# VectorE normalizes one pair further ahead in the x W stage of a graph and product-key attention kernel

## The chip, the cores and the metric

The kernel runs on one core of a Trainium2 chip. A core has five engines that run side by side and wait for each other through semaphores: TensorE (PE: matmuls and transposes), VectorE (DVE), ScalarE (ACT), GpSimd (POOL) and SyncE (SP, which issues DMA transfers here). The metric is the device time of one launch in microseconds (us); the time before is the median of three runs.

## What is computed

x has 3327 rows of 128 numbers and is worked on in 26 tiles of 128 rows. The first part is a graph attention over an adjacency matrix, the second a product-key attention with eight heads:

```python
x = x + gnn(layernorm(x), adj, W, a)
#   Wh = h @ W;  e = leaky_relu(Wh @ a1 + (Wh @ a2).T);  softmax over the neighbours;  elu(att @ Wh)
x = x + ffn(layernorm(x), Wq_pk, pk_keys, Wq, keys_table, values_table, Wo)
#   per head: top 16 of product keys, 16 gathered rows of keys and values per token,
#   softmax mix of them, causal attention, projection by Wo
```

The change lies in the first line only, where every tile of x is normalized, turned and multiplied with W ("x W").

## The kernel before

The kernel writes out one instruction stream for each engine and orders the streams by semaphores. Every engine takes its own stream in order. It goes through these stages:

1. A start: loads of x, W and the first adjacency rows (SyncE), mean and variance of all tiles (VectorE, lines 937 to 944).
2. The x W stage. The 26 tiles are taken as 13 pairs, in a loop of two pairs a turn (`pairs`), and each buffer is there for even and for odd pairs (`b`). For pair u:
   - VectorE normalizes both tiles into `hn[:, b]` (line 933, called from `norm_pair`, lines 952 to 956). It waits for `normT_ready` first, which ScalarE raises when it has emptied pair u-2. This semaphore starts at 2.
   - PE turns both tiles into the bank `psT[b]` (`turn_pair`, lines 460 to 465).
   - ScalarE copies the turned tiles into `hTs[:, b]` (line 684; its copies are recorded on line 660) and raises `normT_ready`.
   - PE multiplies them with W into `psS[b]` (line 473) and with the second vector of a into `psG[b]`, which is psO or psQ (line 475), and raises `wh_ps`. It waits for the turned tiles and for both banks to be free. In PE's stream the turn of pair u stands in front of the products of pair u-1.
   - VectorE copies the products with W from `psS[b]` into `Whx` (`wh_out`, line 949) and raises `wh_ready`; ScalarE copies the others into `wh2` (line 689, on record on line 660).
   In VectorE's stream the order is: normalize pair u, copy the products of pair u-1, normalize pair u+1, and so on.
3. 26 graph rows (masks and maxima on VectorE from line 974 on, exponentials on ScalarE, turns on line 497 and products on line 514 on PE). The first three are done alone; the others go beside the first two heads of the second part.
4. Eight heads of product-key attention over 26 tiles. For each tile VectorE finds the 16 rows, GpSimd gathers them from a table (line 435), VectorE mixes them (lines 1163 and 1166), and PE and ScalarE do the attention.

The diff touches only VectorE's stream in stage 2.

Of the kernel before, what the change touches and what calls it, by code (L numbers as in the profile page):

```python
# [5 lines left out]
def gat_then_product_key_attention(nc, x, adj, W, WT, a, wqpkT, keysT, Wq, kv_table, Wo, out):  # L6
# [15 lines left out]
    NT = -(-N // P)  # L22
# [29 lines left out]
    with ctx:  # L52
# [6 lines left out]
        def sem(name):  # L59
            return ctx.enter_context(nc.semaphore(name))  # L60
# [89 lines left out]
        hn = prT[:, :, 2 * P:4 * P].rearrange("p b (q d) -> p b q d", d=D)  # L150
# [36 lines left out]
        norm_ready, normT_ps, normT_ready = sem("norm_ready"), sem("normT_ps"), sem("normT_ready")  # L187
# [22 lines left out]
        def held(eng, name):  # L210


            eng.sem_inc(tick[name], 1)

        def pairs(eng, body, start):


            if (NT // 2 - start) % 2:
                body(start, start % 2)
                start += 1  # L220
            with eng.Fori(0, (NT // 2 - start) // 2) as r:
                for k in range(2):
                    body(r * 2 + (start + k), (start + k) % 2)
# [677 lines left out]
        def _(dve):  # L901
# [30 lines left out]
            def normalize(i, to):  # L932
                return v.tensor_scalar(to, xs[:, bass.ds(i, 1), :].rearrange("p o d -> p (o d)"),
                                       mv[:, bass.ds(i, 1), 0:1].rearrange("p o d -> p (o d)"),
                                       rstd[:, bass.ds(i, 1)], ALU.subtract, ALU.mult)
# [10 lines left out]
            def wh_out(u, b):  # L946
                dve.wait_ge(wh_ps, u + 1)
                held(dve, "dve")
                v.tensor_copy(Whx[:, bass.ds(u * 2, 2), :].rearrange("p o d -> p (o d)"), psS[b][:, 0:2 * (D + 1)])\
                    .then_inc(wh_ready, 1)  # L950

            def norm_pair(u, b):

                dve.wait_ge(normT_ready, u + 1)
                normalize(u * 2, hn[:, b, 0, :])
                normalize(u * 2 + 1, hn[:, b, 1, :]).then_inc(norm_ready, 1)
                wh_out(u - 1, 1 - b)

            normalize(0, hn[:, 0, 0, :])
            normalize(1, hn[:, 0, 1, :]).then_inc(norm_ready, 1)  # L960
            pairs(dve, norm_pair, 1)
            wh_out(NT // 2 - 1, (NT // 2 - 1) % 2)


# [308 lines left out]
```

## Time and profile before

| | |
|---|---|
| median of 3 runs | 4403.48 us (4402.01 to 4405.15) |
| the profiled execution, its own time | 4403.85 us |
| span of its trace | 4402.0 us |
| PE busy | 2735.7 us (62%) |
| VectorE busy | 3426.3 us (78%) |
| ScalarE busy | 1907.3 us (43%) |
| GpSimd busy | 3224.9 us (73%) |

Times in the rows count from the start of the span. The x W stage lies at 19.6 to 68.1 us. PE's matmuls are pipelined, and their ends are modelled; starts are read more safely than ends. PEld is PE's loading of weights, which overlaps its matmuls. PEclk, the granted clock of TensorE, is a share of full speed (1.00 is 2.4 GHz, 0.50 is 1.2 GHz).

### The profile page before, as it was taken

The numbers are of one execution on the slowest core, as the hardware profiler recorded it, in microseconds if no ns is written. First come the engines' busy times: TensorE is split into PE (matmuls) and PEld (weight loads), VectorE is DVE, ScalarE is ACT, GpSimd is POOL, SyncE is SP. The second block draws the span as 40 slices with busy tenths as digits, with TensorE's granted clock in tenths as the row PEclk, the third lists the DMA queues.
The fourth block names the chain that finished last, engine by engine and source line by source line (L and its number), as shares of the span: only waits on it lengthen the run. The fifth ranks groups of instructions, "written<-read, shape, count | busy, mean of one in ns | idle before, by whom it ended". The sixth has DMA issues, their size and how long they took to land.

```text
span 4402.0 us, 54871 instructions
## 1 busy us (share of the span) xinstructions
PE 2735.7 (62%) x14056; PEld 2029.5 (46%) x14056; DVE 3426.3 (78%) x12526; ACT 1907.3 (43%) x4419; POOL 3224.9 (73%) x3340
## 2 busy tenths in 40 slices
PE   5555667788874567545674567735675456745577
PEld 3444545566652455334452345523554244533455
DVE  5888899999876777777786777767777677877775
ACT  3444556677652345323452234522454234522345
POOL 0777777777777777777777777777777777777774
PEclk9667889999996789777896688957898678966789
DMA  3455545454333333333333333333333333333332
GB/s 84 119 139 133 141 133 143 130 140 131 107 107 105 106 106 106 107 106 106 106 107 106 105 106 106 108 105 106 106 106 108 106 106 106 106 108 109 109 109 74
DMA packets 173879, 490.07 MB, mean 111 GB/s; under 512 B 55117, under 2 KB 62923, under 8 KB 170219
## 3 DMA queue, kind: packets, MB, share of 16 engines
q0 software_dynamic: 159744, 436.42, 34.9%
q1 hardware_dynamic: 13802, 49.92, 4.5%
q8 instruction: 123, 2.02, 0.2%
q14 instruction: 210, 1.72, 0.1%
HBM read 484.42 MB, written 1.70 MB: 110 GB/s over the span
## 4 chain that ended last, share of the span: by engine, by line
POOL 51%; issue 20%; DVE 13%; PE 8%; DMA 4%; ACT 4%; SPq 0%; POOLq 0%; DVEq 0%; ACTq 0%
POOL gath L435 51%; DVE psV L1166 4%; DMA gath<-in_kv_table,rowi 4%; PE psO L575 2%; DVE rneg L1204 2%; PE psS L597 2%; PE psO L514 1%; PE psT L556 1%; ACT short L818 1%; ACT prT L660 1%; DVE part L1093 1%; ACT short L660 1%; PE psT L497 1%; ACT srow L720 1%; DVE srow L981 1%
## 5 line engine op out<-in xcount | busy, mean ns | idle before, releaser
L435 POOL DMA_INDIRECT gath<-in_kv_table,rowi x3328 | 3223.3, 969 | 1137.5 <-issue 996.9
L1166 DVE SCALAR_TENSOR_TENSOR psV<-gath,wmix,psV 128x256 f32<-128x256 f32 x2912 | 1396.2, 479 | 556.1 <-DMA gath<-in_kv_table,rowi 534.0
L575 PE MATMUL psO<-vals,prT 128*128 128x128 f32 x5616 | 942.3, 324 | 906.5 <-ACT prT L660 905.8
L575 PEld LDWEIGHTS psO<-vals,prT 128*128 128x128 f32 x5616 | 852.0, 233 | 975.9 <-ACT prT L660 915.1
L597 PE MATMUL psS<-keys,qT 128*128 128x512 f32 (+3 forms) x1568 | 824.6, 672 | 148.8 <-ACT keys L660 133.1
L660 ACT ACTIVATE prT<-psT 128x512 f32<-128x512 f32 (+3 forms) x979 | 514.4, 547 | 491.2 <-PE psT L556 391.2
L597 PEld LDWEIGHTS psS<-keys,qT 128*128 128x128 f32 x1568 | 297.8, 219 | 595.4 <-issue 240.5
L660 ACT ACTIVATE srow<-psS 128x512 f32<-128x512 f32 (+2 forms) x628 | 342.7, 553 | 410.5 <-PE psS L597 345.2
L556 PE MATMUL psT<-ident,srow 128*128 128x128 f32 x2256 | 373.2, 299 | 0.0
L760 ACT ACTIVATE fexp<-fin,fneg 128x16 f32<-128x16 f32 x208 | 63.5, 305 | 691.3 <-DVE fneg L1065 691.3
L1204 DVE TENSOR_REDUCE rneg<-srow 128x1 f32<-128x3072 f32 (+25 forms) x162 | 324.6, 2004 | 31.1 <-ACT srow L660 31.1
L1163 DVE TENSOR_SCALAR psV<-gath,wmix 128x256 f32<-128x256 f32 x208 | 101.4, 488 | 278.1 <-DMA gath<-in_kv_table,rowi 249.2
L556 PEld LDWEIGHTS psT<-ident,srow 128*128 128x128 f32 x2256 | 303.9, 158 | 0.0
L828 ACT ACTIVATE srow<-srow,rneg 128x3072 f32<-128x3072 f32 (+25 forms) x162 | 287.0, 1771 | 1.5 <-DVE rneg L1204 1.3
L583 PE MATMUL psQ<-ident,kvm 128*128 128x128 f32 x208 | 69.3, 333 | 338.2 <-DVE kvm L1166 337.2
L855 ACT ACTIVATE oS<-psO,rrec 128x128 f32<-128x128 f32 x208 | 76.2, 366 | 343.9 <-PE psO L575 243.8
L514 PE MATMUL psO<-Whx,prT 128*128 128x128 f32 x1352 | 194.7, 292 | 9.5 <-ACT prT L660 9.5
L583 PEld LDWEIGHTS psQ<-ident,kvm 128*128 128x128 f32 x208 | 32.0, 154 | 365.5 <-issue 364.5
L550 PE MATMUL psY<-wo_now,oT 128*128 128x128 f32 x416 | 111.6, 353 | 137.6 <-ACT oT L660 128.6
L514 PEld LDWEIGHTS psO<-Whx,prT 128*128 128x128 f32 x1352 | 179.3, 207 | 16.4 <-issue 16.1
L660 ACT ACTIVATE sims<-psS 128x256 f32<-128x256 f32 x205 | 78.7, 384 | 183.1 <-PE psS L525 183.1
L550 PEld LDWEIGHTS psY<-wo_now,oT 128*128 128x128 f32 x416 | 68.7, 207 | 182.4 <-ACT oT L660 172.8
(152 smaller groups left out, 4142.4 us busy)
## 6 DMA issues: line engine op xcount, KB each, us to landing
gath<-in_kv_table,rowi POOLq DMA_INDIRECT x3328
srow<-in_adj SPq DMA_DIRECT2D x24, 1455.6 KB, 9.2
srow<-in_adj SPq DMA_DIRECT2D x23, 207.9 KB, 10.5
out_x<-xs SPq DMA_DIRECT2D x25, 64.0 KB
keys<-in_adj SPq DMA_DIRECT2D x1, 1455.6 KB, 14.9
vals<-in_adj SPq DMA_DIRECT2D x1, 1455.6 KB
wq_now<-in_Wq SPq DMA_DIRECT2D x8, 64.0 KB, 2.4
wo_now<-in_Wo SPq DMA_DIRECT2D x8, 64.0 KB, 1.9
```

Source lines behind the costliest of these rows:

```text
L435: pool.indirect_dma_start(gath[:, q, k, :], None, kv_table, bass.IndirectOffsetOnAxis(ap=rowi[:, q, k:k + 1], axis=0))\
L514: one = mm(psO[:, 0:D], prT[:, n % 2, b * P:(b + 1) * P], Whx[:, j, 0:D], start=(j == 0), stop=(j == NT - 1))
L550: mm(ps_y, oT[:, :], wo_now[:, own(first, i), :], start=True, stop=True).then_inc(y_ps, 1)
L556: one = tr(psT[turn_parity(first, i, c)][:, b * P:(b + 1) * P], scores_of(first, i)[:, (c * C + b) * P:(c * C + b + 1) * P], ident[:, :])
L575: one = mm(psO[:, 0:D], prT[:, turn_parity(first, i, c), b * P:(b + 1) * P], vals[:, own(first, i), j, :], start=(j == 0), stop=(j == tile ...
L583: tr(ps_k, kvm[:, i % 2, 0:D], ident[:, :]).then_inc(k_ps, 1)
L597: one = mm(score_bank(first, i, c)[:, 0:w], qT[:, :], keys[:, own(first, i), c * CH:c * CH + w], start=True, stop=not diagonal)
L660: return nc.scalar.activation(dst, src, ACT.Copy)
L828: nc.scalar.activation(s[:, 0:w], s[:, 0:w], ACT.Exp, bias=rneg[:, 1 - q:2 - q], accum_out=rsum[:, 1 - q, 0:1])\
L1163: done[0] = step(v.tensor_scalar(dst, gath[:, q, 0, :], wmix[:, q, 0:1], None, ALU.mult))
L1166: one = v.scalar_tensor_tensor(dst, gath[:, q, k, :], wmix[:, q, k:k + 1], kv_sum, ALU.mult, ALU.add)
L1204: v.tensor_reduce(rneg[:, 1 - q:2 - q], scores_of(first, i - 1)[:, 0:(tile(first, i - 1) + 1) * P], AX.X, ALU.max, negate=True).then_inc(r ...
```

## The change

VectorE's order in the x W stage becomes: normalize pair u, copy the products of pair u-2. The pairs 0 and 1 are normalized ahead of the loop, which begins with pair 2, and the copies of the last two pairs follow behind it. Both pairs ahead of the loop now go through the wait for `normT_ready` too. The other engines' streams stay as they are.

```diff
-            def norm_pair(u, b):
-
+            def normalize_pair(u, b):
                 dve.wait_ge(normT_ready, u + 1)
                 normalize(u * 2, hn[:, b, 0, :])
                 normalize(u * 2 + 1, hn[:, b, 1, :]).then_inc(norm_ready, 1)
-                wh_out(u - 1, 1 - b)
-
-            normalize(0, hn[:, 0, 0, :])
-            normalize(1, hn[:, 0, 1, :]).then_inc(norm_ready, 1)
-            pairs(dve, norm_pair, 1)
+
+            def norm_pair(u, b):
+
+                normalize_pair(u, b)
+                wh_out(u - 2, b)
+
+            normalize_pair(0, 0)
+            normalize_pair(1, 1)
+            pairs(dve, norm_pair, 2)
+            wh_out(NT // 2 - 2, (NT // 2 - 2) % 2)
             wh_out(NT // 2 - 1, (NT // 2 - 1) % 2)
```

## Rows read from the trace of the kernel before

**Rows 1.** The page's costliest groups: busy, mean ns; idle before, mostly from.

```profile
L435 POOL DMA_INDIRECT gath<-in_kv_table,rowi x3328 | 3223.3, 969 | 1137.5 <-issue 996.9
```

**Rows 2.** Busy time by stretch: stretch, length, engines' busy time, clock, DMA.

```profile
core 0: us, PE busy (x) PEld busy (x) DVE busy (x) ACT busy (x) POOL busy (x), PEclk, DMA share, GB/s
...
19.60:68.10 48.50, 31.41 (x104) 21.94 (x104) 13.08 (x40) 9.99 (x26) 0.00 (x0) 1.00 0.30 71
68.10:110.40 42.30, 21.68 (x118) 19.13 (x119) 38.15 (x86) 26.22 (x44) 0.00 (x0) 0.84 0.17 41
110.40:1100.00 989.60, 670.02 (x3925) 517.68 (x3924) 911.85 (x3052) 585.77 (x1374) 759.88 (x722) 0.84 0.50 134
```

**Rows 3.** Waits in the x W stage: who, for whom, total us, times, longest.

```profile
DVE Whx L949 <- PE psO L475: 17.9, 7, 3.2
DVE Whx L949 <- PE psQ L475: 16.2, 6, 2.7
```

**Rows 4.** One turn of the stage in time: start, duration, engine, line, operation, [idle].

```profile
59.02 0.61 DVE L933 TENSOR_SCALAR prT<-xs,mv,rstd 128x128 f32 x2 [0.24 <-issue]
...
59.69 0.48 PE L464 MATMUL psT<-ident,prT 128*128 128x128 f32 x1 [1.58 <-DVE prT L933]
...
60.17 1.07 PE L473 MATMUL psS<-Wsb,prT 128*128 128x129 f32 x4
60.41 0.38 ACT L660 ACTIVATE prT<-psT 128x256 f32<-128x256 f32 x1 [1.72 <-PE psT L465]
...
61.03 1.06 PE L475 MATMUL psO<-prT,oS 128*128 128x256 f32 x2
...
62.35 0.43 DVE L949 COPY Whx<-psS 128x258 f32 x1 [2.72 <-PE psO L475]
62.71 0.61 DVE L933 TENSOR_SCALAR prT<-xs,mv,rstd 128x128 f32 x2
```

**Rows 5.** The same view at the start of the stage.

```profile
21.00 0.38 ACT L660 ACTIVATE prT<-psT 128x256 f32<-128x256 f32 x1 [1.94 <-PE psT L465]
...
21.62 1.20 PE L473 MATMUL psS<-Wsb,prT 128*128 128x129 f32 x4
...
22.61 1.06 PE L475 MATMUL psO<-prT,oS 128*128 128x256 f32 x2
...
24.98 0.48 PE L464 MATMUL psT<-ident,prT 128*128 128x128 f32 x1 [1.30 <-DVE prT L933]
```

**Rows 6.** The same view at the end of the stage.

```profile
63.38 0.47 PE L464 MATMUL psT<-ident,prT 128*128 128x128 f32 x1 [1.29 <-DVE prT L933]
...
66.43 1.06 PE L475 MATMUL psO<-prT,oS 128*128 128x256 f32 x2
...
68.24 1.89 DVE L974 TENSOR_SCALAR srow<-srow 128x3327 f32<-128x3327 int32 x1
```

**Rows 7.** PE alone in order of time, in three of the graph rows.

```profile
125.34 1.06 PE L497 MATMUL psT<-ident,vals 128*128 128x128 f32 x4
...
127.33 0.60 PE L497 MATMUL psT<-ident,vals 128*128 128x128 f32 x4
127.77 1.06 PE L514 MATMUL psO<-Whx,prT 128*128 128x128 f32 x8
...
186.66 1.94 PE L497 MATMUL psT<-ident,srow 128*128 128x128 f32 x8 [5.79 <-ACT srow L720]
...
226.14 1.94 PE L497 MATMUL psT<-ident,srow 128*128 128x128 f32 x8 [4.36 <-issue]
```

**Rows 8.** PE alone by stretch: stretch, length, busy, granted clock, DMA share, GB/s.

```profile
126.00:127.00 1.00, 1.00 (x7) 0.65 0.47 131
...
191.00:192.00 1.00, 1.00 (x9) 0.72 0.44 131
...
232.00:233.00 1.00, 1.00 (x9) 0.74 0.43 131
```

**Rows 9.** Busy time by stretch, columns as in rows 2, two further stretches.

```profile
36.00:40.00 4.00, 2.40 (x8) 1.66 (x8) 1.27 (x5) 0.77 (x2) 0.00 (x0) 1.00 0.00 0
1700.00:1800.00 100.00, 71.89 (x447) 52.83 (x444) 81.59 (x288) 53.97 (x107) 75.62 (x80) 1.00 0.37 107
```

## The prediction

> **What bounds the kernel now.** I read the page first, from the end. GpSimd's gathers (line 435) are 3223.3 us of work and 996.9 us of gaps that wait for nothing but the issue of the next one [rows 1]: 4220.2 us in all. None of them runs before 110.40 us [rows 2], and from there to the end of the span are 4402.0 - 110.4 = 4291.6 us. So from its first gather on GpSimd stands still for only some 71 us. VectorE is nearly as full up to 1100 us: 911.85 of 989.60 us [rows 2]. Both begin behind a serial start-up, so what the start-up loses or wins should come out at the end nearly one for one.
>
> The change lies in that start-up, in the stage from 19.60 to 68.10 us that forms x W. There no engine is full: PE 31.41 us, VectorE 13.08 us, ScalarE 9.99 us of 48.50 us [rows 2]. The waits of this stage say why: VectorE waited 17.9 + 16.2 = 34.1 us in front of its copy of the products (line 949), each of 13 times for the last of PE's products, line 475 [rows 3]. One turn of the loop in order of time shows the circle [rows 4]: VectorE normalizes two tiles (59.02 to 59.63), PE turns them from 59.69, does the products of the pair before from 60.17 and 61.03, VectorE copies these at 62.35, and normalizes the next pair only behind this copy, at 62.71. PE then waits for that. The circle is 62.71 - 59.02 = 3.69 us. From the turn of pair 2 (24.98) [rows 5] to the turn of pair 12 (63.38) [rows 6] are 38.40 us, 3.84 us a pair; every second pair carries about 0.30 us more (2 x 3.84 - 3.69 = 3.99), which shows as 0.24 us of idle time put down to issue [rows 4]: the branch of VectorE's loop.
>
> **The change, part by part.** No operation is added or taken away: 26 normalizations and 13 copies stay. Two waits (pairs 0 and 1) are added; the semaphore starts at 2, so they let through at once, and nothing queued behind them waits. VectorE's loop makes 5 turns instead of 6 and one body is written out: 0.30 us of branch less at most, inside the sum below. No DMA and no queue but VectorE's is moved.
>
> What moves is the normalization of pair u: today VectorE does it behind the copy of pair u-2, with the change in front of that copy and behind that of pair u-3. Its own wait is for ScalarE to have emptied pair u-2 (line 684), 0.38 us begun right behind PE's turn [rows 4], so it ends long before the products of u-2 do. Queued behind that wait are the copy of u-2, then PE, which needs the copy two pairs later, and ScalarE by way of PE. The circle normalize - turn - products - copy - normalize is now passed once for two pairs instead of once for one.
>
> *At the present pace of PE.* PE's share of a pair is 0.48 us from first turn to first product (59.69 to 60.17), 0.86 us for the four at line 473 (60.17 to 61.03) and as much for the two at line 475, which are twice as wide: 2.20 us, and 1.06 - 0.86 = 0.20 us until the last result is out [rows 4]. The circle asks for 3.69 or 3.99 us for two pairs, PE for 2 x 2.20 = 4.40 us. So PE becomes the bound, with 0.4 to 0.7 us to spare, and works without a gap.
> Start: pair 0 is emptied at 21.00 + 0.38 = 21.38, so pair 2 is normalized 0.61 us later, by about 22.05; PE is at the products of pair 0 from 21.62, at line 475 from 22.61 [rows 5], and free 0.86 us behind that, at 23.47. Pair 2 is turned then, instead of at 24.98. Ten pairs at 2.20 us put pair 12 at 45.47. From there to the end it was 66.43 + 1.06 - 63.38 = 4.11 us [rows 6], so 49.6 instead of 67.49: 17.9 us gained.
>
> *PE's clock.* The column of the granted clock says 1.00 in this stage [rows 2], but it holds that value from the start of the records. The durations say otherwise: four products took 1.07 us [rows 4], as four turns did at 125.34 (1.06 us), while at 127.33 four took 0.60 us [rows 7]; the granted clock rose from 0.50 to 1.00 between them [rows 8]. So the stage runs at 1.2 GHz. Between 100 and 240 us there are five stretches in which PE starts at 0.50 and works without a gap; in all five the clock rose while they lasted. The shortest delay is 186.66 to 191.56, 4.9 us, the longest 226.14 to 232.52, 6.4 us [rows 7, 8] (0.72 over a microsecond means a rise at 0.56 of it, 0.74 at 0.52). In the stage of before PE had a gap of over 1 us in each pair and stayed slow. With the change its work is unbroken from 21.62, so I expect the rise at 26.5 to 28.0, and take 27.2.
> Behind it four 128-wide operations take 0.44 us (127.33 to 127.77) against 0.86, a factor of 0.51: a pair 1.12 us, and 0.60 - 0.44 = 0.16 us for the last result. The circle of two pairs loses (2.20 + 0.20) - (1.12 + 0.16) = 1.12 us: 3.99 - 1.12 = 2.87 us where it holds the branch, once in two pairs. That is more than PE's 2.24, so VectorE's circle bounds again, with 1.43 us a pair. Whether the clock stays up with such gaps: from 1700 to 1800 us PE stood idle for 28 of 100 us and the clock was 1.00 throughout [rows 9]; here it would stand for 0.31 of each 1.43 us.
> Pair 3 is turned at 25.67, pair 4 at 27.5 (at 27.2 us, 0.67 us of slow work are left, now 0.34). Eight pairs at 1.43 us: pair 12 at 38.9. The tail shrinks to (4.11 - 0.20) x 0.51 + 0.16 = 2.2 us: 41.1 instead of 67.49, **26.4 us gained**.
>
> The trace of before cannot show the pace behind the rise, so both bounds: not faster than PE alone, 1.12 us a pair, 8 x 0.31 = 2.5 us more gain (28.9); not slower than without a rise (17.9). I take 1.43, as every part of that circle is a row; PE's sequencer may add to it when the waits between turn and products are no longer covered by slow work.
>
> A rule on the branch: my rows give VectorE's loop 0.30 us a turn. The Trainium skill, "Advanced Engine Details and Errata", section Control Flow Timing, gives about 51 ns for a plain and 108 ns for a comparing branch, 0.16 us together; by an estimate from these the circle would be 2.73 us and the gain about 0.6 us larger. I keep the row.
>
> **Behind the stage.** VectorE goes on with line 974 at 68.24, 0.75 us behind the last product [rows 6]; it needs the first rows of adj. All transfers of the start had landed before 36 us (DMA share 0.00 from 36 to 40 us) [rows 9], ahead of 41.9: nothing is late there, and a margin of 5 us remains. If that cover failed, only the overhang would be lost. PE then idles until ScalarE has the exponentials of the first row, as before, so the first graph row starts at the slow clock as it does now. SP's later loads hang on PE's turns and move along.
>
> **The rivals.**
> 1. *The clock does not rise.* For it: it stayed low in this stage. Against it: the five stretches. 4403.85 - 17.9 = 4386.0.
> 2. *The circle stays one pair long*: the normalization ahead of the copy is itself held until the products are done, so nothing is gained. For it: VectorE keeps its order, and a held normalization holds the copy behind it. (The Trainium skill, "TensorE: Matmul & The Clock Gate", section "Architectural detail: the array is 16× 32×32, not 1× 128×128", says the same: ACT and DVE are strict FIFO.) Against it: what it waits for is ScalarE's emptying of pair u-2, a turn earlier. 4403.9.
> 3. *The gain is eaten behind the stage* by VectorE or GpSimd waiting for something that did not move. I find nothing such but the first transfers, which have landed. Between 4390 and 4404, say 4398.
> 4. *Slower: row loads collide with gathers.* The loads of the 23 adj rows behind the first three go beside the gathers. If they meet them at a worse moment, VectorE waits at line 1166. To eat 26.4 us and 9 more, each must cost 35/23 = 1.5 us more than now; at 3 us each it would be 69 - 26.4 = 43 us slower, 4446. Against it: loads and gathers both hang on the chain that moves as a whole, so their order should stay.
>
> **How the numbers follow.** The profiled execution has a span of 4402.0 us and took 4403.85, 0.4 above the median of 4403.48. Forecast: 4403.85 - 26.4 = 4377.5. Chances: forecast 0.62, rival 1 0.20, rival 2 0.06, rival 3 0.07, rival 4 0.05. The range takes in the faster bound (4403.85 - 28.9 = 4375) and rival 1 (4386.0), each with about 2 us for the spread of runs: 4373 to 4388; outside it are 0.18. What can be told from no change is 0.2%, 8.8 us: faster is below 4394.7. Forecast, rival 1 and about half of rival 3 lie there (0.86); the rest of 3 and rival 2 are no change (0.09); rival 4 is slower (0.05).
>
> **What would show it.** Starts of line 464 first 2.20 us apart, then about 1.43; durations at line 473 halving near 27 us; VectorE's waits in front of line 949 down from 34.1 us to a few; line 974 at about 42 us, the first gather at about 84 us, and every later landmark earlier by the same amount. Durations that stay at 1.07 us mean rival 1; starts still 3.84 apart, rival 2; an early first gather with a late end, rival 3 or 4, told apart by line 1166's wait for gathers. I would be wrong if PE, without a gap by this arithmetic, has gaps after all, or if the last gather is not tied to the first.

## The result, and the profile after

| | before | after |
|---|---|---|
| median of 4 runs | 4402.74 us | 4377.77 us (4375.72 to 4380.52) |
| the profiled execution, its own time | 4403.85 us | 4377.84 us |
| span of its trace | 4402.0 us | 4376.0 us |
| first gather | 110.46 us | 83.92 us |

The ratio is 0.994, with a 95% interval of 0.9927 to 0.9952: 25.0 us less between the medians, 26.0 us between the profiled executions. Timed once more beside the experiments, on another occasion, the changed kernel gave 0.9934 (0.9921 to 0.9948), 29.9 us between the medians. The forecast was 4377.5 us, 26.4 us less.

GpSimd's gathers (the page's costliest groups of the changed kernel; columns and row of before in [rows 1]):

```profile
L435 POOL DMA_INDIRECT gath<-in_kv_table,rowi x3328 | 3224.4, 969 | 1111.3 <-issue 995.9
```

The work and the gaps for issue are what they were (3223.3 and 996.9 us). What fell is the idle time in front, by 26.2 us. Busy time by stretch (columns and stretches of before in [rows 2]):

```profile
19.60:42.00 22.40, 18.33 (x104) 14.02 (x104) 13.52 (x41) 9.82 (x27) 0.00 (x0) 1.00 0.61 147
42.00:84.00 42.00, 21.82 (x119) 19.27 (x120) 37.73 (x85) 25.88 (x45) 0.08 (x1) 0.67 0.16 41
84.00:1073.60 989.60, 670.37 (x3922) 518.91 (x3920) 910.24 (x3050) 584.15 (x1372) 758.75 (x721) 0.83 0.50 134
```

The same 104 matmul records of the x W stage now lie in 22.40 us instead of 48.50, and take 18.33 us of PE instead of 31.41. The two stretches behind it, cut to about the lengths of before, hold the same work: only the first stage changed.

The 0.67 in the clock column of the second one, against 0.84 before, is no difference in the work: the record of before says 1.00 up to its first change near 96 us, that of now up to 45.6 us. The first graph row begins at the low clock in both, as forecast: eight turns took 1.94 us at 79.92 before and at 53.38 now.

The waits in the x W stage (who, for whom, total, times, longest; before in [rows 3]):

```profile
DVE Whx L949 <- PE psO L475: 5.2, 6, 1.8
...
DVE Whx L949 <- PE psQ L475: 1.5, 3, 0.7
```

34.1 us of waiting in front of the copy have become 6.7. The stage in order of time, from the products behind the turn of pair 2 (before in [rows 4 to 6]):

```profile
24.28 1.01 PE L473 MATMUL psS<-Wsb,prT 128*128 128x129 f32 x4
...
25.13 0.60 PE L475 MATMUL psQ<-prT,oS 128*128 128x256 f32 x2
...
33.82 0.61 DVE L933 TENSOR_SCALAR prT<-xs,mv,rstd 128x128 f32 x2 [0.23 <-ACT prT L660]
...
36.16 0.43 DVE L949 COPY Whx<-psS 128x258 f32 x1 [0.76 <-PE psO L475]
...
36.81 0.61 DVE L933 TENSOR_SCALAR prT<-xs,mv,rstd 128x128 f32 x2 [0.23 <-ACT prT L660]
...
37.48 0.33 PE L464 MATMUL psT<-ident,prT 128*128 128x128 f32 x1 [0.49 <-DVE prT L933]
...
37.77 0.68 PE L473 MATMUL psS<-Wsb,prT 128*128 128x129 f32 x4
...
38.29 0.60 PE L475 MATMUL psO<-prT,oS 128*128 128x256 f32 x2
38.73 0.27 PE L464 MATMUL psT<-ident,prT 128*128 128x128 f32 x1
...
40.35 0.60 PE L475 MATMUL psO<-prT,oS 128*128 128x256 f32 x2
...
41.70 1.89 DVE L978 TENSOR_SCALAR srow<-srow 128x3327 f32<-128x3327 int32 x1
```

There are two things to see. PE's four products at line 473 take 1.01 us at 24.28, and the 0.60 us of the next two at line 475, 25.13, are the pace of the high clock: it rose near 25.1 us. And two pairs now share one circle, from the normalization at 33.82 to that at 36.81, 2.99 us. (Line 978 is line 974 of before, moved by the four lines that the change adds.)

### The profile page after: what moved, and what is told of

Same layout as the page of the kernel before. It is cut to its first block, busy times and chain, and to the rows that moved or that the text cites. A ratio compares the mean times of both kernels' runs of the same rounds, so it can differ in the third digit from the quotient of the medians.

```text
span 4376.0 us, 54862 instructions
## 1 busy us (share of the span) xinstructions
PE 2735.9 (63%) x14056; PEld 2029.9 (46%) x14056; DVE 3425.2 (78%) x12526; ACT 1907.1 (44%) x4419; POOL 3226.0 (74%) x3340
## 4 chain that ended last, share of the span: by engine, by line
POOL 52%; issue 20%; DVE 13%; PE 7%; DMA 4%; ACT 3%; POOLq 0%; SPq 0%; DVEq 0%; ACTq 0%
POOL gath L435 52%; DVE psV L1170 4%; DMA gath<-in_kv_table,rowi 4%; DVE rneg L1208 2%; PE psO L575 2%; PE psS L597 1%; PE psO L514 1%; ACT short L818 1%; DVE part L1097 1%; ACT short L660 1%; PE psT L556 1%; ACT prT L660 1%; PE psT L497 1%; DVE srow L985 0%; ACT srow L720 0%
## 5 line engine op out<-in xcount | busy, mean ns | idle before, releaser
L1208 DVE TENSOR_REDUCE rneg<-srow 128x1 f32<-128x3072 f32 (+25 forms) x162 | 324.7, 2005 | 26.9 <-ACT srow L660 26.9
```

The source lines that it names most:

```text
L1208: v.tensor_reduce(rneg[:, 1 - q:2 - q], scores_of(first, i - 1)[:, 0:(tile(first, i - 1) + 1) * P], AX.X, ALU.max, negate=True).then_inc(r ...
```

## The experiments

**The clock without the new order.** In the kernel before, PE turns a constant tile six times in the gap ahead of each pair (all but the first), into a bank that nobody reads in this stage.

```diff
             def norm_pair(u, b):
+                for _ in range(6):
+                    tr(psY[:, 0:P], ident[:, :], ident[:, :])
                 turn_pair(u, b)
```

> VectorE's order is that of the kernel before. PE does six extra turns of a constant tile into a bank that nobody reads, ahead of its wait for each normalized pair, in the gap of 1.3 to 1.5 us that it has there. Theory (two shares: the longer circle, and the clock that rises because PE has no gap): the clock rises in the stage though the order is the old one, and the one-pair circle shrinks from 3.84 to about 2.7 us a pair; some 10 pairs at 1.1 us less and a shorter tail make about 11.5 us, 4391. Rival A (the whole gain of the change is the clock): 4378. Rival B (the clock is worth nothing while the circle is one pair long, or does not rise): 4402.7, starts of the turns still 3.84 us apart.

4395.24 against 4406.51 us of the kernel before on the same chip: 11.3 us less, ratio 0.9974 (0.9964 to 0.9984). PE alone in order of time, then VectorE alone:

```profile
24.20 0.84 PE L479 MATMUL psY<-ident 128*128 128x128 f32 x6
25.69 0.33 PE L464 MATMUL psT<-ident,prT 128*128 128x128 f32 x1 [0.65 <-DVE prT L935]
```

```profile
36.26 0.61 DVE L935 TENSOR_SCALAR prT<-xs,mv,rstd 128x128 f32 x2
...
39.20 0.61 DVE L935 TENSOR_SCALAR prT<-xs,mv,rstd 128x128 f32 x2 [0.24 <-issue]
```

Six turns in 0.84 us are the high clock: the first six, at 20.78, took 1.49 us. It rose near 24.2 us with the old order, and every later product is fast too. The six ahead of pair 1 hold up the first products by 0.87 us (22.49 against 21.62). From pair 2 on PE still waits for the normalization (0.65 us on the second row), so there the added turns hold up nothing. The circle is still one pair long, but 2.94 us (or 2.69, where the branch is not in it) instead of 3.84 on average. So the clock is a part by itself, worth some 11 us with the old order. Both rivals fall: it is neither everything nor nothing.

**The new order without the clock's gain.** The changed kernel, with PE doing each turn and product over again, so that a pair costs at the high clock what it cost at the low one.

```diff
-                tr(psT[b][:, 0:P], hn[:, b, 0, :], ident[:, :])
-                tr(psT[b][:, P:2 * P], hn[:, b, 1, :], ident[:, :]).then_inc(normT_ps, 1)
+                for _ in range(2):
+                    tr(psT[b][:, 0:P], hn[:, b, 0, :], ident[:, :])
+                    one = tr(psT[b][:, P:2 * P], hn[:, b, 1, :], ident[:, :])
+                one.then_inc(normT_ps, 1)
...
+                for _ in range(2):
+                    ...   # lines 472 to 475, the last one as `one`
+                one.then_inc(wh_ps, 1)
```

> The order of the change, but PE does each turn and each product of the stage over again, so that at the risen clock it needs about 2.2 to 2.4 us a pair, what one pair took at the low clock. Theory: PE is the bound then, with starts of the turns about 2.3 us apart and hardly a gap; the stage ends some 13 us later than with the change, and the time is about 4391, so the order without the clock's gain is worth about 12 us. Rival (VectorE's circle of two pairs holds the pace whatever PE does): 1.5 us a pair and 4378. Rival (the circle is in truth one pair long): a pair takes PE's doubled work and VectorE's steps in a row, some 3.8 us, and the time is 4400 or more.

4389.79 against 4406.51 us: 16.7 us less, 0.9963 (0.9949 to 0.9977). PE in this kernel, without a gap:

```profile
33.32 0.27 PE L465 MATMUL psT<-ident,prT 128*128 128x128 f32 x1
...
35.52 0.27 PE L465 MATMUL psT<-ident,prT 128*128 128x128 f32 x1
```

The pairs start 2.20 us apart (the next one at 37.71), which is the prediction's pace for PE as the bound at the low clock, and neither 3.8 (a circle one pair long) nor 1.5 (a circle that holds the pace whatever PE does). The gain is near the 17.9 us that the prediction gave the order alone. The expectation put the gain of the order at 12 us, some 5 us too low. In the trace the stage ended 9.7 us later than with the change (last product at 50.01 + 0.60 against 40.95), not 13. A pace of 2.20 instead of 2.3 us makes about 1 us of that, and the clock, which rose near 23.5 us here, under 1 us; the rest was not traced to a cause.

**A delay behind the stage.** In the changed kernel VectorE does 40 statistics of one tile, each waited for, before the first adjacency row.

```diff
             dve.wait_ge(wh2_ready, NT // 2 + 2)
+            for _ in range(40):
+                need(step(v.bn_stats(stat6[:, 0, :], xs[:, 0, :])))
```

> The order of the change, and behind the stage VectorE does 40 statistics of a tile one by one, each waited for, about 0.33 us each by the 0.29 us of one plus its wait: some 13.2 us on VectorE ahead of the first adjacency row. Theory (the rest of the kernel hangs on the start-up as a whole, one for one): 4377.8 + 13.2 = 4391.0, the first gather at 83.9 + 13.2 = 97.1 us. Rival (the work behind the stage has slack that swallows a part, or waits for something that does not move): a third or more of the delay is gone by the end, 4386 or less.

The forty statistics took 13.10 us. The stage was followed by the first row at 54.44 instead of 41.70 us, and the first gather came at 96.59 instead of 83.92, 12.67 us later, or 13.05 later counted from the first turn of the stage, which this execution began 0.38 us sooner. The median is 4394.57 us, 11.9 below the kernel before on this chip (0.9971, 0.9959 to 0.9982). The changed kernel was not timed beside it; from its gains elsewhere, 25.0 and 29.9 us between medians, the delay cost 13 to 18 us, and the spans of the profiled executions differ by 12.0 (4388.0 against 4376.0). So the rival, a third or more of it swallowed, falls: what the start-up loses, the end loses. To the microsecond this is not shown, as the seven runs spread over 6.9 us.

**VectorE's loop written out.**

```diff
-            pairs(dve, norm_pair, 2)
+            for u in range(2, NT // 2):
+                norm_pair(u, u % 2)
```

> The order of the change, VectorE's loop of the stage written out, so it has no branch there. Theory: the 0.23 us in which VectorE stands still in front of every second pair, which the profile puts down to ScalarE's copy of the turned tiles, is the loop's branch; it goes, two pairs take 2.7 instead of 3.0 us, and the stage ends about 1.3 us earlier than the 41.0 us of the change. Rival (the profile's releaser is right and ScalarE's copy holds VectorE): the 0.23 us stay, two pairs take 3.0 us.

VectorE in this kernel, in order of time, with one of ScalarE's copies:

```profile
31.59 0.43 DVE L949 COPY Whx<-psS 128x258 f32<-128x258 f32 x1 [0.52 <-PE psO L475]
31.92 0.38 ACT L660 ACTIVATE prT<-psT 128x256 f32<-128x256 f32 x1
31.93 0.59 DVE L933 TENSOR_SCALAR prT<-xs,mv,rstd 128x128 f32<-128x128 f32 x2
...
34.48 0.59 DVE L933 TENSOR_SCALAR prT<-xs,mv,rstd 128x128 f32<-128x128 f32 x2
```

Where the changed kernel has 0.65 us from the start of the copy (36.16) to that of the normalization (36.81), 0.23 of it idle and put down to ScalarE, the written-out loop has 0.34. The idle time is gone, so it was the loop: its branch, with whatever register work a turn needs, which the edit takes out together. The releaser on the row, ScalarE's copy, is only the event that came last by the profile. The normalization does not wait for it, and here it starts at 31.93, while that copy runs from 31.92 to 32.30. Two pairs take 2.55 instead of 2.99 us (about 2.5 in a second profile of this version); 0.31 of the 0.44 is the turn of the loop, the rest a copy that starts sooner behind the last product (0.14 us behind its end instead of 0.26). The first row of adj begins at 39.35 us instead of 41.70; 0.31 of this is that the execution began the stage sooner. Its only run took 4378.31 us against 4406.51 of the kernel before on that chip, and one run says little; the next experiment times this version.

**The written-out loop timed, and PE warmed ahead of the stage.** Timed together with the changed kernel:

```diff
             pe.wait_ge(simw_ready, 2)
+            for _ in range(26):
+                tr(psY[:, 0:P], ident[:, :], ident[:, :])
```

> The changed kernel once more, as the measure for the runs beside it. Both theories: about 25 us faster than the kernel before, a ratio of 0.994; the first gather at about 83.9 us.

> VectorE's loop of the stage written out, timed. In its single look the first gather came 3.6 us ahead of that of the change. Theory (one for one): some 3 us faster than the change, a ratio to the kernel before of 0.9933. Rival (what the start-up wins beyond the change is lost behind it): the same time as the change, 0.994.

> VectorE's loop written out, and PE does 26 turns of a constant tile ahead of the stage, where it stands still from 14.5 to 20.3 us. Theory (the clock rises behind gap-free work and the first pairs of the stage are slow only for lack of it): four products take 0.6 us from the first pair on, the stage ends 1 to 1.5 us ahead of the loop written out alone, and the kernel is 4 to 5 us faster than the change. Rival (the rise needs the work of the stage itself): the first pairs stay at 1.07 us, and nothing is won on the written-out loop.

> The change with the 26 turns ahead of the stage alone, VectorE's loop as in the change. Theory: fast products from the first pair on, two pairs still 3.0 us apart, the stage over about 1 to 1.5 us ahead of the change's 41.0 us. Rival: the clock rises where it did, near 25 us, and the stage ends at 41.0 us.

| | first gather | span of the profiled execution | median of 5 | ratio to before (4405.45 us) |
|---|---|---|---|---|
| the change | 83.26 | 4376.5 | 4375.53 | 0.9934 (0.9921 to 0.9948) |
| loop written out | 81.33 | 4372.3 | 4374.85 | 0.9934 (0.9921 to 0.9948) |
| both | 79.28 | 4378.6 | 4378.25 | 0.9935 (0.9922 to 0.9949) |
| PE warmed alone | 81.80 | 4375.8 | 4377.64 (one run) | |

PE alone in the kernel with PE warmed and the loop of the change:

```profile
14.72 5.10 PE L460 MATMUL psY<-ident 128*128 128x128 f32 x26 [0.47 <-ACT simw L662]
...
21.42 0.68 PE L475 MATMUL psS<-Wsb,prT 128*128 128x129 f32 x4
```

The four products of the first pair take 0.68 us instead of the 1.20 of [rows 5]: with work ahead of it the stage begins at the high clock. The stage is over about 1.2 us sooner (first row of adj at 40.16 instead of 41.36). Both edits together bring the first gather 4.0 us ahead of the change, but no median shows it. The page's line of the gathers says where it went in the profiled execution. With both edits the idle time in front of the gathers is 1106.9 us, about what the written-out loop alone has (1107.7), but the same 3328 gathers took 3230.7 us instead of 3224.3, 6.4 us more, and the spans differ by 6.3. Whether that is chance or follows from the edit is open: five runs with a spread of 4 to 6 us don't tell 2 to 4 us from nothing. So of the expectations for these two versions neither the theory (3 to 5 us faster) nor the rival is shown, and neither version is shown to beat the change. The expectation for the clock at the start of the stage did come out.

## Why the prediction held, and where a term was off

1. **One for one from the start-up to the end.** The first gather came 26.54 us sooner, the span is 26.0 shorter, and the delay of the third experiment reached the end with no loss that can be measured. Over all ten profiled executions the first gather lies anywhere from 79.28 to 110.46 us, and what follows it takes 4291.0 to 4299.3 us. Shifts of ten and more us are carried through; the few us of the last table lie within that spread and were not found at the end.
2. **The circle of two pairs.** Forecast 2.87 us at the high clock, measured 2.99. PE's part is the term that was off: forecast 1.28 us from the turn to the last result, measured 38.29 + 0.60 - 37.48 = 1.41. I had scaled the whole part by 0.51. In the pair that PE begins after a wait the first product starts 0.29 us behind the turn and line 475 0.52 behind line 473; in the pair behind it, 38.73, the same steps take 0.21 and 0.45 us (products at 38.94 and 39.39). The prediction named this as what could be added. The eight pairs from pair 4 on took 11.70 us against 11.44, 0.26 more; their first circle, 2.70 us, was still shorter.
3. **The clock's rise.** This step missed: the prediction expected it at 26.5 to 28.0 us and took 27.2; it came near 25.1 here and near 23.9 in the second profile of the changed kernel. The five stretches of before gave 4.9 to 6.4 us from the start of gap-free work to the rise; here it was 3.1 us from the products at 22.01, or 4.4 from the first turn at 20.69, with a gap of 0.2 us between. The mechanism is shown (filled gaps bring the rise with the old order, 26 turns bring it ahead of the stage); why it came sooner than in the five stretches is open. It brought pair 4 forward: 27.03, less the 0.39 us by which this execution began the stage later, against 27.5. A still earlier rise gave nothing more: in the second profile it came 0.9 us sooner, counted from the first turn, and from that turn to the end of the last product both take 20.26 us: VectorE begins to normalize pair 5 7.08 us behind the first turn in both, held by its own circle. Through PE's gaps of 0.49 us a circle the clock stayed high, as forecast.
4. **The sum.** The last product ended at 40.35 + 0.60 = 40.95 against 41.1. The late start (0.39), the early rise (0.9 the other way) and the slower circle (0.26) nearly cancel. That the forecast lies within 0.3 us of the median is luck to this extent, and to a further one: the same change gave 25.0 us between the medians of one occasion and 29.9 on another.
5. **The order at PE's bound.** 2.20 us a pair, with no gap, is what the second experiment shows, and 16.7 us against 17.9 for the order alone. (It stands in for the low clock: PE does the work twice at the high one.) The two shares measured apart, 16.7 and 11.3, add up to 28.0; together they gave 25.0 and 29.9. The traces say it more sharply. From the first turn to the end of the last product the stage takes 47.19 us before, 35.63 with the gaps filled, 30.42 with the doubled work and 20.26 with the change: 11.56 and 16.77 us less apart, 26.93 together. So they are nearly a sum, 1.4 us short of it.
6. **The branch.** Forecast 0.30 us a turn of the loop, measured 0.31 (0.65 - 0.34). The Trainium skill, "Advanced Engine Details and Errata", section Control Flow Timing, gives about 51 ns for a branch that is always taken and about 108 ns for a compare-and-branch; one of each, an estimate, is 0.16 us. The trace says 0.31 us for all that goes with a turn of the loop, and decides.
7. **The rivals.** Rival 1 falls by the durations at lines 473 and 475, rival 2 by the 2.99 us for two pairs. Rivals 3 and 4 fall by the landmarks: VectorE's wait for gathers between 70 and 1000 us was 40.2 us before and is 40.8 now, and the last row load was issued at 1047.37 instead of 1072.64, 25.3 us sooner.

## What to carry to other kernels

Where no engine of a stage is full, follow one circle through the engines and ask how many units of work pass in one round: moving one engine's step ahead of its own wait can double that number without an added operation. Then ask what the filled gap does to TensorE's clock, since that came with the order and brought some two fifths of the gain here (11.6 us of the stage by itself, 10.2 on top of the order, of 26.9). And read a short idle time in front of an instruction with care: the releaser that a row names may be an event that the instruction doesn't wait for, and writing a loop out shows whether it is the loop.

## What the runs showed of the hardware that was not expected

The clock rose sooner behind gap-free work than in any of the five stretches of before, where it took 4.9 to 6.4 us: 3.3 us in the kernel with doubled work (20.19 to about 23.5) and 3.9 in the one with filled gaps (20.33 to about 24.2). It also rose while PE did nothing but turns: of 26 turns of a constant tile from 14.72 us on, the first came 0.21 us apart, those after about 19 us 0.11. And the granted clock stood at 1.00 in the records from the start, through stretches whose durations were those of 0.50; in the first microseconds of a trace the durations are the better witness.
